# Small stores of a mixture-of-experts kernel issued piece by piece, and a constant row added by one bfloat16 product

**Trace summary.** One profiled execution on the slowest core, in us unless ns is written; L12 is line 12 of the kernel. 1 busy time (PEld: TensorE's weight loads), 2 busy tenths in 40 slices (PEclk: granted clock), 3 DMA queues, 4 the chain that ended last, 5 costly groups with the idle time before them and its releaser, 6 DMA issues.

```text
span 1457.0 us, 46122 instructions
## 1 busy us (share of the span) xinstructions
PE 1359.1 (93%) x14603; PEld 1274.1 (87%) x14604; DVE 977.4 (67%) x2637; ACT 808.5 (55%) x1772; POOL 577.6 (40%) x565
## 2 busy tenths in 40 slices
PE   5899959999994689999999999999999999999996
PEld 3677747777773689999999999999999999999996
DVE  4678848888884646666666666666666666666663
ACT  3767746777773435555555555555555555555552
POOL 0255535555655323333333333333333333333333
PEclk9999989999997799999999999999999999999999
DMA  1153362222222255555555555555555555555552
GB/s 50 38 151 111 107 81 75 72 73 72 65 72 65 80 140 131 137 137 137 137 137 137 137 137 137 137 137 135 136 134 136 132 134 134 133 135 133 139 138 41
DMA packets 152514, 165.66 MB, mean 114 GB/s; under 512 B 21663, under 2 KB 123802, under 8 KB 152474
## 3 DMA queue, kind: packets, MB, share of 16 engines
q1 hardware_dynamic: 118714, 143.10, 32.5%
q0 software_dynamic: 33760, 22.04, 11.5%
HBM read 132.55 MB, written 32.60 MB: 113 GB/s over the span
## 4 chain that ended last, share of the span: by engine, by line
PE 64%; issue 1%; DVE 1%; DMA 1%; POOL 1%; SPq 1%; POOLq 0%; ACT 0%; DVEq 0%; ACTq 0%
PE bank L1002 63%; PE bank L1316 1%; DMA routed_rows<-rows,rows_i 0%; POOL routed_rows L410 0%; SPq L335 0%; DMA raw_tile<-in_up_weights 0%; SPq L334 0%; DMA out_rows<-weighted,rows_in 0%; POOLq L76 0%; POOL xn L391 0%; DVE w_tile L856 0%; POOL rstd L382 0%; POOL out_rows L448 0%; PE bank L1229 0%; DVE hidden_unit L954 0%
## 5 line engine op out<-in xcount | busy, mean ns | idle before, releaser
L1002 PE MATMUL bank<-x_high,w_tile 128*128 128x256 f32 x3090 | 572.2, 287 | 11.8 <-DVE hidden_unit L954 7.1
L448 POOL DMA_INDIRECT out_rows<-weighted,rows_in x206 | 332.4, 1614 | 631.3 <-DVE weighted L969 562.1
L1002 PEld LDWEIGHTS bank<-x_high,w_tile 128*128 128x128 f32 x3090 | 483.3, 193 | 12.6 <-issue 6.6
L1002 PE MATMUL bank<-x_low,w_tile 128*128 128x256 f32 x1545 | 438.5, 284 | 0.0
L1002 PE MATMUL bank<-down_weights,hidden_unit 128*128 x3296 | 384.9, 275 | 1.7 <-DVE hidden_unit L957 1.7
L1002 PEld LDWEIGHTS bank<-down_weights,hidden_unit 128*128 128x128 f32 x3296 | 377.2, 192 | 1.9 <-issue 1.9
L954 DVE TENSOR_TENSOR hidden_unit<-bank,silu_unit 128x512 f32<-128x512 f32 x309 | 213.8, 692 | 152.3 <-ACT silu_unit L607 135.8
L1002 PEld LDWEIGHTS bank<-x_low,w_tile 128*128 128x128 f32 x1545 | 297.3, 192 | 0.0
L607 ACT ACTIVATE silu_unit<-bank 128x512 f32<-128x512 f32 x309 | 184.6, 598 | 179.2 <-PE bank L1002 179.0
L856 DVE TENSOR_TENSOR w_tile<-raw_tile,w_tile 128x512 fp32r<-128x512 f32 (+1 forms) x412 | 266.1, 646 | 8.7 <-ACT w_tile L558 8.7
L558 ACT ACTIVATE w_tile<-raw_tile 128x512 fp32r<-128x512 f32 (+1 forms) x412 | 244.8, 595 | 8.8 <-DMA raw_tile<-in_up_weights 8.8
(11 more groups left out here) (111 smaller groups left out, 1275.6 us busy)
## 6 DMA issues: line engine op xcount, KB each, us to landing
raw_tile<-in_up_weights SPq DMA_DIRECT2D x103, 512.0 KB, 3.6
raw_tile<-in_up_weights SPq DMA_DIRECT2D x103, 448.0 KB
rows_in<-routed_rows SPq DMA_DIRECT2D x103, 130.0 KB, 2.2
x_in<-in_x SPq DMA_DIRECT2D x32, 128.0 KB, 2.3
x_again<-in_x SPq DMA_DIRECT2D x32, 128.0 KB
out_rows<-x SPq DMA_DIRECT2D x32, 128.0 KB, 2.0
routed_rows<-xn SPq DMA_DIRECT2D x32, 128.0 KB
down_weights<-in_down_weights SPq DMA_DIRECT2D x9, 448.0 KB
```

Of the source, the lines that this page charges most:

```text
L448: pool.indirect_dma_start(out[:, :], bass.IndirectOffsetOnAxis(rows_in[slot][:, half, AT_TOKEN:].bitcast(I32), 0), weighted[n][half][:], N ...
L1002: return pe.matmul(o_, l_, r_, start=start, stop=stop)
```

**Old kernel.**

- median of the runs: 1463.56 us (1463.04 to 1463.75)
- the profiled execution: 1458.84 us
- its span, first to last instruction: 1457.0 us
- PE busy, PEld busy: 1359.1 us (93%), 1274.1 us (87%)
- DVE, ACT, POOL busy: 977.4 us (67%), 808.5 us (55%), 577.6 us (40%)
- DMA moved: 165.66 MB, mean 114 GB/s

**Task.**

```python
x = x + attention(layernorm(x), ctx, ctx, Wq, bq, Wk, bk, Wv, bv, Wo, bo)   # ... @ Wo + bo
h = layernorm(x)
out = swiglu(h, shared_gate_up, shared_down)
top_p, sel = top_k(softmax(h @ gate_weight.T), 2)       # and normalised to sum 1
for e in range(8):
    out = out + cw[..., e:e+1] * swiglu(h, gate_up[e], down[e])   # cw: weight of expert e
x = x + out
```

**Change tried.** Five edits.

- The tags are stored in 8 pieces of 1024 rows in place of 4 of 2048, one piece in each of turns 16 to 23; in turns 16 to 22 each is followed by one of the 7 spare tiles, in turn 23 by the output's 256 rows.
- The 8 tails are stored two in each of the first four loop turns of stage B, behind `load_rows` of the second and of the fourth step.
- The constant row is split at the start into three bfloat16 parts (four more DVE operations, each waiting for the one before it), and six small DMAs from SP copy the parts to rows 0 to 2 of `const_rows`, now 128 x 256 in bfloat16 (the row twice, side by side). SP issues them between its turn 0 and its turn 1, when `const_step` is 8; PE waits for 8 too before its turns, and for the copies (`const_stored`) before the first `project`.
- `project` makes one bfloat16 product of 256 columns (`three_rows`, whose rows 0 to 2 are ones, by `const_rows`) and adds both halves of the `wo` product to it, in place of two float32 products of the constant.
- The 128 columns of `row0_ones` leave the constants that SP loads at the start (925 columns become 797).

```diff
@@ sync
+            def store_tags(n):
+                rows_of = TOKENS // TAG_PIECES
+                sp.dma_start(routed[bass.ds(n * rows_of + SHARED_AT, rows_of), D:],
+                             t["shared_tags"][bass.ds(n, 1), :, :].rearrange("n r c -> (n r) c")).then_inc(s["tags_stored"], 16)
+
+            def store_tail(e):
+                tail = sp.value_load(tail_i[0:1, bass.ds(e, 1)], min_val=0, max_val=EXPERTS * REGION - TAIL * P)
+                sp.dma_start(routed[bass.ds(tail, TAIL * P), :].rearrange("(n p) r -> p n r", p=P), zero_rows)\
+                  .then_inc(s["tails_stored"], 16)
...
             sp.wait_ge(s["consts_ready"], 4)
-            for n in range(FIRST):
+            turn(0)
+            sp.wait_ge(s["const_step"], 8)
+            for part in range(PARTS):
+                for h in range(2):
+                    sp.dma_start(const_rows[part:part + 1, h, :], const_parts[:, part, :]).then_inc(s["const_stored"], 16)
+            for n in range(1, FIRST):
                 turn(n)
...
-            for n in range(4):
-                sp.dma_start(routed[SHARED_AT + n * (TOKENS // 4):SHARED_AT + (n + 1) * (TOKENS // 4), D:], t["shared_tags"][n, :, :])\
-                  .then_inc(s["tags_stored"], 16)
-            for n in range(SPARE):
-                sp.dma_start(routed[SPARE_AT + n * TILE:SPARE_AT + (n + 1) * TILE, :].rearrange("(n p) r -> p n r", p=P),
+            with sp.Fori(FIRST + EXPERTS + 1, FIRST + EXPERTS + 1 + SPARE) as n:
+                turn(n)
+                piece = n - (FIRST + EXPERTS + 1)
+                store_tags(piece)
+                sp.dma_start(routed[bass.ds(piece * TILE + SPARE_AT, TILE), :].rearrange("(n p) r -> p n r", p=P),
                              zero_rows[:, 0:2, :]).then_inc(s["zeros_stored"], 16)
+            turn(FIRST + EXPERTS + 1 + SPARE)
+            store_tags(SPARE)
             sp.dma_start(out[TOKENS:TOKENS + TILE, :].rearrange("(n p) r -> p n r", p=P), zero_rows[:, 0:2, 0:D])\
               .then_inc(s["zeros_stored"], 16)
-            with sp.Fori(FIRST + EXPERTS + 1, PAIRS) as n:
+            with sp.Fori(FIRST + EXPERTS + 2 + SPARE, PAIRS) as n:
                 turn(n)
...
             sp.wait_ge(s["tails_ready"], 1)
-            for e in range(EXPERTS):
-                tail = sp.value_load(tail_i[0:1, e:e + 1], min_val=0, max_val=EXPERTS * REGION - TAIL * P)
-                sp.dma_start(routed[bass.ds(tail, TAIL * P), :].rearrange("(n p) r -> p n r", p=P), zero_rows)\
-                  .then_inc(s["tails_stored"], 16)
-            with sp.Fori(0, SHARED_TURNS) as k:
+            with sp.Fori(0, EXPERTS // 2) as k:
+                for j in range(SLOTS):
+                    tile_loads(k, j)
+                    if j % 2:
+                        store_tail(k * 2 + j // 2)
+            with sp.Fori(EXPERTS // 2, SHARED_TURNS) as k:
                 for j in range(SLOTS):
                     tile_loads(k, j)
@@ vector
             dve.memset(const_rows[:], 0.0)
+            dve.memset(three_rows[:], 0.0).then_inc(s["const_step"], 1)
+            dve.wait_ge(s["const_step"], 1)
+            dve.memset(three_rows[0:PARTS, :], 1.0).then_inc(s["const_step"], 1)
...
-            dve.wait_ge(s["const_step"], 1)
-            dve.tensor_tensor(const_rows[0:1, :], b_heads[0:1, 0:D], bo_row[:], ALU.add).then_inc(s["const_step"], 1)
+            dve.wait_ge(s["const_step"], 3)
+            dve.tensor_tensor(const_row[:], b_heads[0:1, 0:D], bo_row[:], ALU.add).then_inc(s["const_step"], 1)
+            dve.wait_ge(s["const_step"], 4)
+            dve.tensor_copy(const_parts[:, 0, :], const_row[:]).then_inc(s["const_step"], 1)
...
+            dve.tensor_tensor(const_parts[:, 2, :], const_left[:], const_parts[:, 1, :], ALU.subtract).then_inc(s["const_step"], 1)
@@ tensor
                 need(pe, "o_fullT_ready", p + 1)
+                if isinstance(p, int) and p == 0:
+                    pe.wait_ge(s["const_stored"], 16 * 2 * PARTS)
+                mm(b_wo[:, 0:2 * D], three_rows[:], const_rows[:].rearrange("p h d -> p (h d)"), stop=False)
                 for h in range(2):
-                    mm(b_wo[:, h * D:(h + 1) * D], o_fullT[:, h, :], wo, stop=False)
-                    last = mm(b_wo[:, h * D:(h + 1) * D], row0_ones, const_rows[:], start=False)
+                    last = mm(b_wo[:, h * D:(h + 1) * D], o_fullT[:, h, :], wo, start=False, stop=h == 1)
                 last.then_inc(s["wo_done"], 1)
...
-            pe.wait_ge(s["const_step"], 2)
+            pe.wait_ge(s["const_step"], 8)
```

More of the change, by code:

```diff
@@ L51 @@
 SHARED_AT = SPARE_AT + SPARE * TILE
+TAG_PIECES = SPARE + 1
 TAIL = 2
@@ L54 @@
 SLOTS = 4
+PARTS = 3
 HIGHS_AT, LOWS_AT = PAIRS + 1, PAIRS + 4
@@ L120, in build @@
         bk_slot = sb("bk_slot", [P, SIDES, 2])
-        const_rows = sb("const_rows", [P, D])
+        const_row, const_left = sb("const_row", [1, D]), sb("const_left", [1, D])
+        const_parts = sb("const_parts", [1, PARTS, D], BF16)
+        const_rows, three_rows = sb("const_rows", [P, 2, D], BF16), sb("three_rows", [P, P], BF16)
         x_in, ctxT = sb("x_in", [P, 2, D]), sb("ctxT", [D, 2, KEYS])
@@ L323, in _ @@
                 if n == PAIRS + 2:
-                    sp.wait_ge(s["tags_stored"], 16 * 4)
+                    sp.wait_ge(s["tags_stored"], 16 * TAG_PIECES)
                     sp.wait_ge(s["shared_stored"], 16 * AHEAD)
@@ L913, in _ @@
             dve.wait_ge(s["bf16_ready"], 5)
-            dve.wait_ge(s["const_step"], 1)
-            dve.tensor_tensor(const_rows[0:1, :], b_heads[0:1, 0:D], bo_row[:], ALU.add).then_inc(s["const_step"], 1)
+            dve.wait_ge(s["const_step"], 3)
+            dve.tensor_tensor(const_row[:], b_heads[0:1, 0:D], bo_row[:], ALU.add).then_inc(s["const_step"], 1)
+            dve.wait_ge(s["const_step"], 4)
+            dve.tensor_copy(const_parts[:, 0, :], const_row[:]).then_inc(s["const_step"], 1)
+            dve.wait_ge(s["const_step"], 5)
+            dve.tensor_tensor(const_left[:], const_row[:], const_parts[:, 0, :], ALU.subtract).then_inc(s["const_step"], 1)
+            dve.wait_ge(s["const_step"], 6)
+            dve.tensor_copy(const_parts[:, 1, :], const_left[:]).then_inc(s["const_step"], 1)
+            dve.wait_ge(s["const_step"], 7)
+            dve.tensor_tensor(const_parts[:, 2, :], const_left[:], const_parts[:, 1, :], ALU.subtract).then_inc(s["const_step"], 1)
             dve.memset(down_weights[:].rearrange("p (e c) -> p e c", c=DOWN)[:, :, WHOLE * D:], 0.0).then_inc(s["padded"], 1)
@@ L1439 @@
     tokens = np.stack([part + n * P for n in range(BATCHES) for _ in range(TOP)], axis=1).astype(np.int32).view(np.float32)
-    tags = np.zeros((4, TOKENS // 4, 2), np.float32)
+    tags = np.zeros((TAG_PIECES, TOKENS // TAG_PIECES, 2), np.float32)
     tags[:, :, 0] = 1.0
-    tags[:, :, 1] = np.arange(TOKENS).astype(np.int32).view(np.float32).reshape(4, -1)
+    tags[:, :, 1] = np.arange(TOKENS).astype(np.int32).view(np.float32).reshape(TAG_PIECES, -1)
     arrays = {
@@ L1457 @@
         "shape_consts": np.concatenate([
-            np.eye(P), part[:, None] < part[None, :], np.tile(part[:, None] == 0, (1, P)),
+            np.eye(P), part[:, None] < part[None, :],
             part[:, None] % (2 * SLOT) // SLOT == np.arange(2),
```

6 lines of the change are left out of this document (3 added, 3 removed).

**Effect.** Faster: a run takes 1.7% less time than it did.

The changed kernel takes **1438.39 us** in the median of four runs (1436.36 to 1439.99), the kernel before 1463.65 us beside it: a ratio of 0.983 (95% interval 0.981 to 0.984), 25.3 us less. The forecast of 1437.7 us is met. The two profiled executions tell a different sum: their spans are 1457.0 and 1437.2 us, only 19.8 us apart, where the prediction's terms gave 25.8. So some terms are wrong, and what made up for them has to be found.

The account below looks back on a forecast made before the run. A ring through ACT, DVE and PE was taken to pace the turns, PE nearly full. Terms -17.8 (tags), -8.7 (tails), +0.7 (start) carried to the median: 1463.56 - 25.8 = 1437.7 us; range for 8 in 10: 1427 to 1446 us.

Parts of the forecast that it names:

- The run of tags removed: Stage A, stores between turns 15 and 16: removing the run of tags and zeros wins 17.8 us.
- Tag pieces at nothing: Turns 16 to 23: one tag piece and zero store a turn cost 0, bounds 0 to 4.6 us over 8 turns.
- Tails, -8.7: Stage B: removing the run of eight tails ahead of a tile's weights wins 8.7 us; spread tails cost 0.
- The cover's second part: Stage B: beyond 1.4 us of weight slack, ACT may be 2.5 us late before PE waits; 3.9 us in all.
- PE's project at 0: Stage A turns: PE has 0.34 us less work, the wait for k_ab grows to about 0.65, turn stays 12.76: 0.
- The ring through ACT: Stage A: a ring through ACT, DVE and PE paces each turn; PE waits 0.31 us for ACT's k_ab.
- The start at +0.7: Start: four chained DVE steps add 1.0 us, smaller constants save 0.3; net +0.7 us (0.4 to 1.9), copies hidden.
- The drain at 0: Drain between the stages: order not changed, set by DVE, POOL and the scatters; no term in the sum.
- PE's share is won: Rival, stage A: PE's shorter project is won too, 10.9 us, giving 1426.8 us; chance 0.09.
- one stall stays: Rival: only one stall goes because another load is late next (the tails), giving 1446.4 us; chance 0.05.
- a piece costs as a DMA: Rival, slower: tag pieces cost by DMA, not rows; x_again 3.3 us late in 8 turns, 1473 us; chance 0.03.
- tag pieces hold x_again: Rival: tag pieces delay x_again, 0.6 us in 8 turns, 4.6 us, giving 1442.3, up to 1446 us; chance 0.10.

Follow-up runs that it names:

- The two groups: Changed kernel with tails in two groups of four: 1440.40 us; with tag pieces and spare tiles in two groups behind turns 16 and 17: 1446.65 us.
- the second: The changed kernel run and profiled once more, nothing altered: 1436.05 us, ratio 0.983 to the kernel before.
- PE saturated: Changed kernel with ten more bfloat16 products of zeros in each project: 1451.15 us against 1436.05 of the changed kernel.

**Why the prediction held, and where it didn't.**

- **The run of tags removed: mechanism right, term too small.** It was 17.8 us in the profiled execution and 17.8 to 21.1 in four traces; alone it was worth 20.9 in time. I took a stall's size from one execution.
- **Tag pieces at nothing: right.** No residual waits, turns 12.75 us. The two groups show that the cover was real and that it ends.
- **Tails, -8.7: right.** 8.8 us in the traces, 8.1 in time; ACT's waits for weights stayed at 1.13 us and less, under the 2.5 that would have shown it wrong. The cover's second part, 2.5 us, was measured as 2.49.
- **PE's project at 0: right, the place of the wait wrong.** I let the wait for k_ab grow to 0.65 us; it stayed at 0.35, and 0.22 appeared ahead of the products with v, which wait for ACT's probsT. In sum 0.57 against the forecast 0.65: PE's busy time fell by 0.26 us a turn (0.73 in 36 us), not 0.34. The ring through ACT is closed earlier than I read.
- **The measure of PE: I leaned on the wrong row.** The rule of the Trainium skill, "Perfetto Trace Analysis", section Identifying the Most-Contended Engine, pointed to the loads' 77% and away from the 97%, and the outcome, nothing won, is the one it gave. But with PE saturated the loads stand at 80% (28.78 of 36) and the products at 99.7%. In the changed kernel the products' share is 34.17 / 36 = 94.9%, and the room found, 0.62 of 12.75 us, is 4.9%. Rule and measurement differ here, and the measurement decides: the products' share told the room, and the loads' 77% was near its own top. What decided was that the ring is closed by ACT, with PE 0.3 us from it.
- **The start at +0.7: the term mis-sized.** The first statistics came 0.56 us later, as they should, but alone in time the product with its start cost 2.2 us, and 2.7 in the mean of traces, past the upper bound of 1.9. Three things were missing: the copies at 0.63 us each delay x of pair 1 by 1.35 us (I had looked at ctxT alone); PE's first products run at one or the other pace; and, the largest part, 1.7 of the 2.7 us, the turns at the raw tiles grew with the wait for x_again there, where I had put nothing. How the remaining 1.0 us divides between chain, copies and pace isn't shown.
- **The drain at 0: not seen.** It was 3.9 us longer in the profiled execution, 1.7 in the second, by a second late scatter in both and a fall of PE's clock in the first.
- **The number.** 1437.7 came out because errors of opposite sign met. In times the three parts alone give -20.9 - 8.1 + 2.2 = -26.8 us, and the whole change -25.3 (-27.8 to -22.8), against the forecast -25.8: the tags gave 3.1 us more than their term, tails and start together 2.1 less, and 1.5 is within what the runs can tell. In the sum of spans (1431.2, against 1437.2) nothing makes up for the start and the drain, since there the tags have their small size. Carrying the differences of one execution to the median assumed that its 4.7 us below the median lay outside the terms; 3.1 of them, as near as the times tell, lay in the tags' term.
- **The rivals.** That PE's share is won, that one stall stays, and that a piece costs as a DMA are each excluded by a run; that tag pieces hold x_again comes true only in groups of four.

**What to carry to other kernels.**

A stall in one trace is a sample: before it is made a term, read the same stall in a second execution, or bound it from both sides. Small stores belong one by one into turns where the load behind them has cover, and the cover is read from when that load is issued and when it is used; grouped past it, the same pieces cost 12.4 us of the 17.8 to 21.1 that the run did (tags), or 3.6 of 8.7 (tails). Shorter work on an engine that waits for another one each turn gave nothing back here, though its row was 97% full.

**What was not expected of the hardware.**

- The same four stores of 2048 rows of 8 bytes held SP for 7.74, 8.12, 9.59 and 11.06 us in four executions; one piece of 1024 rows alone holds it for 0.58.
- The first 16 score products run in 1.09 or 1.98 us, from execution to execution, with 1.00 recorded either way.
- A stop of PE of 1.6 us in stage B (tails in two groups) cost 1.8 us and left the granted clock at 1.00; the long stop at the tags goes with 0.50 and cost 1.4 to 2.0 us more than its wait in four traces.
